# A vision layer with retention and eight experts: other orders on VectorE and GpSimd, and the first expert tiles' adds under opened counts

**Profiler page.** The page is one execution under the profiler, slowest core; times in us unless marked ns, Lnnn a source line. Parts: engine busy times, 40 slices in busy tenths (PEclk is TensorE's granted clock), DMA queues, the critical chain, the costliest instruction groups (busy, mean ns, idle before and its releaser), DMA issues. The chain is left out here.

```text
span 1490.6 us, 28965 instructions
## 1 busy us (share of the span) xinstructions
PE 1298.3 (87%) x8082; PEld 1136.6 (76%) x8083; DVE 1054.2 (71%) x2934; ACT 733.8 (49%) x1400; POOL 1036.0 (70%) x850
## 2 busy tenths in 40 slices
PE   5899999999999999999999943989999999999982
PEld 5688888888888888888888832878787777877772
DVE  3678888988898898889889874545555555555551
ACT  1224333242424334242423324868778888888871
POOL 1346677676766777676767673578888888888887
PEclk9899999999999999999999975989999999999996
DMA  4711222222222222222222245568888888888875
GB/s 163 265 43 67 92 76 87 83 91 72 88 86 77 91 80 87 80 95 72 84 90 77 71 154 203 115 121 146 146 146 145 145 145 146 146 146 146 146 116 64
DMA packets 99409, 167.34 MB, mean 112 GB/s; under 512 B 15360, under 2 KB 75568, under 8 KB 98992
## 3 DMA queue, kind: packets, MB, share of 16 engines
q0 software_dynamic: 53824, 73.47, 26.7%
q1 hardware_dynamic: 45552, 93.47, 20.3%
HBM read 67.13 MB, written 99.76 MB: 112 GB/s over the span
## 5 line engine op out<-in xcount | busy, mean ns | idle before, releaser
L1587 POOL DMA_INDIRECT out<-raw,row_of x288 | 445.8, 1548 | 123.9 <-issue 66.1
L1222 POOL DMA_INDIRECT records<-rec,place_of x256 | 255.6, 999 | 75.1 <-issue 73.3
L1415 PE MATMUL pair<-every,g_hi 128*128 x1152 | 230.9, 292 | 48.6 <-DVE y_full L1543 48.0
L718 ACT ACTIVATE kt_sb<-pair,key_scale 128x256 f32<-128x256 f32 x128 | 50.2, 475 | 411.6 <-PE pair L498 411.6
L1415 PEld LDWEIGHTS pair<-every,g_hi 128*128 128x128 f32 x1152 | 187.7, 195 | 76.8 <-issue 76.6
L1396 PE MATMUL pair<-x_hi,w_sb 128*128 128x512 f32 x576 | 198.6, 406 | 0.0
L1534 DVE TENSOR_TENSOR g_lo<-pair,g_hi 128x512 fp32r<-128x512 f32 x144 | 92.8, 686 | 128.6 <-ACT g_hi L1467 128.6
L1415 PE MATMUL pair<-every,g_lo 128*128 x576 | 165.7, 288 | 0.0
L1476 ACT ACTIVATE raw<-y_full,share 128x256 f32<-128x256 f32 x288 | 123.0, 497 | 55.7 <-DVE y_full L1543 55.4
L410 PE MATMUL pair<-a_hi,qkv_lo 128*128 128x512 f32 x256 | 105.1, 410 | 35.3 <-DVE z_sb L871 34.2
L531 PE MATMUL pair<-z_sb,q_sb 128*128 128x264 f32 x512 | 134.8, 386 | 0.0
(11 more groups left out here) (197 smaller groups left out, 3214.2 us busy)
## 6 DMA issues: line engine op xcount, KB each, us to landing
x_in<-records SPq DMA_DIRECT2D x72, 544.0 KB, 4.6
x_sb<-x_fm SPq DMA_DIRECT2D x32, 512.0 KB, 3.2
out<-r_sb SPq DMA_DIRECT2D x32, 512.0 KB, 3.0
records<-pad SPq DMA_DIRECT2D x15, 544.0 KB, 4.6
out<-raw,row_of POOLq DMA_INDIRECT x288
records<-rec,place_of POOLq DMA_INDIRECT x258, 2.4
raw<-w SPq DMA_DIRECT2D x16, 256.0 KB, 5.7
rope_sb<-rope SPq DMA_DIRECT2D x1, 2048.0 KB, 8.0
```

What stands on the lines that cost most here:

```text
L1222: pool.indirect_dma_start(records, bass.IndirectOffsetOnAxis(ap=place_of[:, j, n, c:c + 1], axis=0), rec[:, j, c, :], None).then_inc(scatt ...
L1415: mm = pe.matmul(dst, x[:, o, k, c * P:(c + 1) * P], w, start=(n == 0), stop=(n == 3 * KC - 1))
L1587: pool.indirect_dma_start(out, bass.IndirectOffsetOnAxis(ap=row_of[:, j, c:c + 1], axis=0), y_sb[:, j, c, :], None, compute_op=ALU.add).th ...
```

**Timings so far.**

| | before |
|---|---|
| median of 3 runs | 1490.98 us (1489.63 to 1491.25) |
| the profiled execution: its own time, its span | 1492.36 us, 1490.6 us |
| PE, DVE, ACT, POOL busy | 1298.3, 1054.2, 733.8, 1036.0 us |
| in 400 to 600 us (first stage): PE, DVE, ACT, POOL busy | 187.20, 175.88, 71.95, 138.57 us |
| in 1000 to 1200 us (second stage): PE, DVE, ACT, POOL busy | 184.19, 108.48, 161.79, 167.12 us |
| in 400 to 600 us: PE idle for `z_sb` of L871, for `by_sin` of L850 | 9.5 us in 8 waits, 3.3 us in 7 |
| in 400 to 600 us: DVE idle ahead of `by_cos`, for the keys' matmuls | 16.0 us in 8 waits, longest 2.3 |
| POOL idle ahead of the first add of the second stage | 23.8 us |

**Reference program.**

```python
h = patches(x + pos_emb) @ dense_w + dense_b          # (16, 1024, 256)
h = concat([cls_tok, h], axis=1)                      # (16, 1025, 256)
a = layernorm(h)
q, k, v = rope(a @ W_Q), rope(a @ W_K), a @ W_V
h = h + ((q @ k.T) * decay_mask(0.96875)) @ v         # causal retention
t = layernorm(h)
probs = softmax(t @ router_w.T)                       # 8 experts
share, experts = top_k(probs, 2)                      # shares scaled to sum 1
out = t
for e in range(8):
    out = out + combine[:, e] * (gelu(t @ w1[e] + b1[e]) @ w2[e] + b2[e])
h = h + out
```

**Change tried.** Three parts. (1) Each of the four `added` semaphores is opened to 16 by a small DMA to a scratch row, waited for by GpSimd at the head of the second stage; all counts are 16 higher, `has_round` with its two steps in the table goes, and tiles 1 to 4 too may ask for a count lower by 64. (2) The subtraction that makes the pixels' low half (`low_x`) goes from GpSimd, where it stood between the two rotations, to VectorE, where it stands at the head of each turn (and once ahead of the first turn, behind the class token's moments). (3) In VectorE's turn `take_shift` and the first two state updates come directly behind `masked`, then `low_a` and the rest of the updates, and `first_moments` goes to the end of the turn.

```diff
--- before.py
+++ after.py
@@ -61,6 +61,7 @@
 MOST = -(-TOKENS // W)
 SCATTERS = 16 * 2 * TILES
 ADDS = 16 * TILES
+OPENED = 16
 PADS = 16 * (NX - MIN_X + 2 + -(-(NX - MIN_X) // 2) + E)
 
 
@@ -208,7 +209,6 @@
         skipped = sb("skipped", [P, NX])
         real_expert = sb("real_expert", [P, NX])
         stays = sb("stays", [P, NX])
-        has_round = sb("has_round", [P, NX])
         adds_before_sb = sb("adds_before_sb", [P, NX])
         record_f = sb("record_f", [P, NX])
         end_of = sb("end_of", [P, E], I32)
@@ -832,6 +832,13 @@
                 dve.tensor_tensor(key_scale[:, j, :], first_rstd[:, j, :], first_rstd[:, j, :], ALU.mult)\
                     .then_inc(scale_done, 1)
 
+            def low_x(i, j):
+                dve.wait_ge(x_hi_done, own(i, j))
+
+                wait(dve, h0_mm, 2 * own(i, j, -1))
+                dve.tensor_tensor(x_lo[:, :, :], x_sb[:, :, :], x_hi[:, :, :].bitcast(F32), ALU.subtract)\
+                    .then_inc(x_lo_done, 1)
+
             def low_a(i, j):
 
                 wait(dve, q_mm, 2 * own(i, j, -1))
@@ -996,6 +1003,7 @@
             dve.memset(pad[:, :, :], 0.0).then_inc(pad_done, 1)
             dve.wait_ge(early_loaded, EARLY)
             take_moments(0, h0[:, 1, :, :], 1, 0)
+            low_x(0, 0)
             dve.wait_ge(router_mm, 1)
             dve.tensor_tensor(router_c[:, :, :], router_sb[:, :, :],
                               pair[3][:, 1, 0:E].unsqueeze(1).to_broadcast([P, KC, E]), ALU.subtract)\
@@ -1060,6 +1068,8 @@
             low_a(0, 0)
 
             def turn(i, j):
+                if lives(i, j, 1):
+                    low_x(image(i, j, 1), parity(j, 1))
                 if lives(i, j, 0):
                     rotate(i, j, 0)
                 if lives(i, j, -2):
@@ -1089,18 +1099,18 @@
                     places(both(i, j, -3), j)
                 if lives(i, j, 0):
                     masked(i, j)
-                if lives(i, j, 1):
-                    first_moments(image(i, j, 1), parity(j, 1))
-                if lives(i, j, 0):
-                    states(i, j, state_tiles(j)[:1])
                 if lives(i, j, -1):
                     take_shift(image(i, j, -1), parity(j, -1))
+                if lives(i, j, 0):
+                    states(i, j, state_tiles(j)[:2])
                 if lives(i, j, 1):
                     low_a(image(i, j, 1), parity(j, 1))
                 if lives(i, j, 0):
-                    states(i, j, state_tiles(j)[1:])
+                    states(i, j, state_tiles(j)[2:])
                 if lives(i, j, -2):
                     keep_ends(image(i, j, -2), j)
+                if lives(i, j, 1):
+                    first_moments(image(i, j, 1), parity(j, 1))
             schedule(dve, turn)
 
 
@@ -1167,12 +1177,9 @@
 
 
             step(dve.tensor_tensor(stays[:, 1:], expert_f[:, 1:], expert_f[:, :NX - 1], ALU.is_equal))
-            step(dve.tensor_scalar(has_round[:, :], adds_before_sb[:, :], float(ADDS), None, ALU.is_gt))
             steps_landed()
 
             step(dve.tensor_tensor(stays[:, 1:], stays[:, 1:], apart_x[:, 1:], ALU.max))
-            steps_landed()
-            step(dve.tensor_tensor(stays[:, 1:], stays[:, 1:], has_round[:, 1:], ALU.mult))
             steps_landed()
             step(dve.scalar_tensor_tensor(stays[:, 1:], stays[:, 1:], -float(ADDS), adds_before_sb[:, 1:], ALU.mult,
                                           ALU.add))
@@ -1192,13 +1199,6 @@
                 pool.wait_ge(var_done[which], turn_no + 1)
                 pool.tensor_tensor(dst[:, 0:tiles], var_eps[which][:, 0:tiles], half[:, 0:tiles], ALU.pow)\
                     .then_inc(rstd_done[which], 1)
-
-            def low_x(i, j):
-                pool.wait_ge(x_hi_done, own(i, j))
-
-                wait(pool, h0_mm, 2 * own(i, j, -1))
-                pool.tensor_tensor(x_lo[:, :, :], x_sb[:, :, :], x_hi[:, :, :].bitcast(F32), ALU.subtract)\
-                    .then_inc(x_lo_done, 1)
 
             def rotate(i, j, m):
 
@@ -1226,7 +1226,6 @@
 
             pool.wait_ge(half_set, 1)
             inverse_deviation(0, 1, 0, first_rstd[:, 1, :])
-            low_x(0, 0)
             pool.wait_ge(split_hi, 1)
             pool.tensor_tensor(qkv_lo[:, :], qkv_sb, qkv_hi[:, :].bitcast(F32), ALU.subtract).then_inc(qkv_split, 1)
 
@@ -1238,8 +1237,6 @@
             def turn(i, j):
                 if lives(i, j, 0):
                     rotate(i, j, 0)
-                if lives(i, j, 1):
-                    low_x(image(i, j, 1), parity(j, 1))
                 if lives(i, j, 0):
                     rotate(i, j, 1)
                 if first_turn(i, j):
@@ -1300,6 +1297,7 @@
         h_mm, gelu_done, g_hi_done, g_lo_done = sem("h_mm"), sem("gelu_done"), sem("g_hi_done"), sem("g_lo_done")
         y_mm, y_full_done, y_done = sem("y_mm"), sem("y_full_done"), sem("y_done")
         added = [sem(f"added{n}") for n in range(STEPS)]
+        opened = nc.dram_tensor("opened", [STEPS, P], F32, kind="Internal").ap()
 
         POOLS = 5
 
@@ -1366,7 +1364,7 @@
 
             schedule(sp, turn)
             for j in range(STEPS):
-                sp.wait_ge(added[j], ADDS * (NX // STEPS))
+                sp.wait_ge(added[j], OPENED + ADDS * (NX // STEPS))
 
         @block.tensor
         def _(pe):
@@ -1469,7 +1467,7 @@
             def weigh(i, j):
 
                 act.wait_ge(share_here, own(i, j))
-                wait(act, added[j], ADDS * i)
+                wait(act, added[j], OPENED + ADDS * i if lives(i, j, -STEPS) else 0)
                 for c in range(TILES):
                     if c % 2 == 0:
                         act.wait_ge(y_full_done, 2 * own(i, j, -1) + c // 2 + 1)
@@ -1519,7 +1517,7 @@
                 e = expert(dve, i, j)
                 dve.wait_ge(x_loaded[j], 16 * (i + 1))
                 wait(dve, y_done, own(i, j, -STEPS))
-                wait(dve, added[j], ADDS * i)
+                wait(dve, added[j], OPENED + ADDS * i if lives(i, j, -STEPS) else 0)
                 dve.sem_inc(apart, 1)
                 dve.tensor_copy(share[:, j, :].unsqueeze(2), x_in[:, j, :, bass.ds(AT_SHARE + e, 1)])
                 dve.tensor_copy(row_of[:, j, :].unsqueeze(2), x_in[:, j, :, AT_ROW:AT_ROW + 1].bitcast(U32))\
@@ -1571,15 +1569,20 @@
             for n in range(POOLS):
                 w_lo(pool, n).then_inc(w_lo_pool, 1)
 
+            for n in range(STEPS):
+                pool.dma_start(opened[n:n + 1, :], ident_sb[0:1, :]).then_inc(added[n], OPENED)
+            for n in range(STEPS):
+                pool.wait_ge(added[n], OPENED)
+
             def turn(i, j):
 
 
 
                 if lives(i, j, -2):
-                    pool.wait_ge(added[(j - 2) % STEPS], ADDS * (at(i, j, -2)[0] + 1))
+                    pool.wait_ge(added[(j - 2) % STEPS], OPENED + ADDS * (at(i, j, -2)[0] + 1))
                 if lives(i, j, -1):
-                    due = nc.values_load(adds_due[0:1, bass.ds(STEPS * i + j, 1)], engines=[pool.engine], min_val=1,
-                                         max_val=ADDS * (NX // STEPS))
+                    due = nc.values_load(adds_due[0:1, bass.ds(STEPS * i + j, 1)], engines=[pool.engine], min_val=OPENED,
+                                         max_val=OPENED + ADDS * (NX // STEPS))
                     pool.wait_ge(added[(j - 1) % STEPS], due)
                 pool.wait_ge(y_done, own(i, j))
                 pool.sem_inc(apart, 1)
@@ -1627,7 +1630,7 @@
         "numbers": np.broadcast_to(np.arange(NX, dtype=f32), (P, NX)),
         "odd_rows": np.where(np.arange(REC - D) == AT_ROW - D,
                              TOKENS + W + np.arange(W).reshape(P, TILES, 1), 0).astype(np.int32),
-        "adds_before": np.broadcast_to(((np.arange(NX) - 1) // STEPS + 1).astype(f32) * ADDS, (P, NX)),
+        "adds_before": np.broadcast_to(((np.arange(NX) - 1) // STEPS + 1).astype(f32) * ADDS + OPENED, (P, NX)),
     }
```

**Effect.** Change in run time: -2.3%.

The changed kernel takes 1457.07 us (median of 4 runs, 1456.36 to 1458.14) beside 1491.12 us (1489.63 to 1493.36) for the kernel before: a ratio of 0.9769, 95% interval 0.9755 to 0.9784, 34.1 us less. Its profiled execution took 1458.14 us, with a span of 1456.4 us.

The account below looks back on a forecast made before the run. The prediction took a TensorE-VectorE loop to bound the first stage and GpSimd's indirect adds the second. Its terms summed as 1491 - 14 - 12.7 + 1 - 0.4 = 1465 us, range 1448 to 1482.

Parts of the forecast that it names:

- The comparison and GpSimd's subtraction held each other off: First stage: VectorE's 128x32 comparison (2.30 us) and GpSimd's pixels_lo subtraction (2.36 us), begun side by side, delayed each other.
- The comparison falls to about 0.2 us, 2.1 us a turn: First stage, VectorE: with the subtraction gone from GpSimd, the comparison falls to about 0.2 us, minus 2.1 us a turn.
- VectorE pays 1.15 us for the subtraction: First stage: the subtraction moved to VectorE costs it 1.15 us, estimated from its 1.23 us by_cos of the same width.
- The new order gives part away: First stage: VectorE idles 2.2 us waiting for rstd; 2.43 us of moments and first state update now come behind it.
- Minus 0.2 us in turns with four state updates, minus 0.8 in those with three, minus 14 us in all: First stage, net change per turn by number of state updates: minus 0.5 us on average, 31 turns, minus 14 us.
- TensorE's own 24.3 us a turn does not bind: First stage: TensorE's own work of 24.3 us a turn does not limit the turn of about 25.9 us.
- GpSimd's four waits in the first tiles' adds go, minus 12.7 us: Second stage: four GpSimd waits for its own adds (13.9 us) go, every later add moves up, minus 12.7 us.
- The start loses about 1 us, the table gains 0.4: Start: about 1 us lost as VectorE waits for the first pixels; two table steps fewer give 0.4 us.
- The strongest case for slower: First stage: GpSimd's 1.3 us first_rstd holds off VectorE's subtraction 31 times, lengthening the rstd wait, 1500 us; slower 0.08.

**Why the prediction was right, and which terms were off.**

The changed kernel takes 1457.1 us where 1465 were predicted and the kernel before took 1491.1. The main cause of the gain is that an elementwise operation went away from GpSimd which had been holding VectorE off: the 31 turns of the first stage gave 21.0 of the 34 us. The other 14 came in the second stage, nearly all from the waits of its first tiles' adds. Of the 8 us by which the sum missed, 7 lie in the turns. In the kernel before, a 128x32 comparison of VectorE took 2.30 us, and ended as GpSimd's 2.36 us subtraction of the pixels ended; in the changed kernel it takes 0.19 us. Putting a subtraction of constants back in GpSimd's old place, with nothing waiting for it, brought the comparison back to 2.29 us and cost 61.7 us; moving the subtraction to VectorE and changing nothing else took the kernel from 1491.2 to 1458.3 us. The Trainium skill states the rule, in "SBUF — State Buffer", section "Who interferes with whom": a VectorE instruction with two SBUF inputs contends with a GpSimd instruction that reads SBUF, and the second to issue waits until the first is done. The traces here agree: in the kernel before and in the one with the subtraction of constants the comparison began 0.11 us after GpSimd's operation and took 2.30 and 2.29 us, and without that operation it took 0.19.

Point by point:

- *The comparison and GpSimd's subtraction held each other off.* Half right: only VectorE was held. GpSimd's subtraction took the same time in the kernel before when no comparison stood beside it, which changes nothing in the sum:

```profile
16.16 2.35 POOL L1200 TENSOR_TENSOR pixels_lo<-x_sb,pixels_hi 128x1024 fp32r<-128x1024 f32 x1 [1.84 <-ACT pixels_hi L697]
```

- *The comparison falls to about 0.2 us, 2.1 us a turn.* Right: 0.19 us; from the start of the key rotation to the end of the query rotation 9.06 us against 11.20.
- *VectorE pays 1.15 us for the subtraction.* Right: the record is 1.23 us, and the next operation starts 1.14 us after it.
- *The new order gives part away, since the shift waits 2.2 us for GpSimd's rstd.* Right in mechanism and size: 2.24 us of idle time, 7.27 us from the shift to the next key rotation where 7.35 was predicted for a turn with four updates. Exchanging the shift with the first two updates, and nothing else, took the changed kernel from 1457.1 to 1430.6 us. Put into the kernel before by itself, the new order is a loss, 1499.2 us against 1491.2.
- *Minus 0.2 us in turns with four state updates, minus 0.8 in those with three, minus 14 us in all.* This is the term that was mis-sized: 0.68 us a turn, 21.0 us. In steady turns the sum held nearly. Those with four updates went from 25.88 to 25.43 us, 0.45 less: up to the shift they became 2.26 us shorter instead of 2.1, and behind it 1.81 longer instead of 1.9. Those with three went from 25.75 to 25.05, 0.70 less. That is 0.57 us on average, or 18 us over 31 turns. The other 3 us come from turns outside this pattern: the third to fifth took 25.78, 26.49 and 26.13 us before, and take 24.55, 24.91 and 25.43 now; the last two, 25.75 and 26.03 us before, take 24.70 and 24.47; the first two together lost 0.3 us. One in the middle took 26.99 before. It took 25.76 in the kernel that changes only the counts and has the same first stage, so about 1 us of the 21.0 belongs to the one execution that was traced, which took 1492.4 us where the median is 1491.1. A sum taken from one turn doesn't see such turns.
- *TensorE's own 24.3 us a turn does not bind.* Right for this kernel; TensorE is busy for 676.7 of the 700 us from 100 to 800. It binds when the turn has come down to 24.38 us, in the kernel with the shift behind two updates, where it is busy for 696.4 of them.
- *GpSimd's four waits in the first tiles' adds go, minus 12.7 us.* Right: from the first add to the sixth tile's first add 37.07 us against 49.83, 12.76 less, and every later add moved with them. With the opened counts alone the kernel took 1475.9 us, 15.3 less. In the changed kernel the second stage gained 1.4 us beyond the 12.76, with adds of 1542 ns on average against 1548; 288 of them make 1.7 us. The difference goes with the counts: all four kernels with opened counts have 1541 or 1542 ns, the three without 1547 or 1548. Why an add became some 6 ns shorter, no run shows.
- *The start loses about 1 us, the table gains 0.4.* 0.85 us lost; 0.58 gained from the last key rotation to the end of the table, and 0.65 lost between it and the first add, which the prediction didn't have.

The strongest case for slower was that VectorE's new subtraction would be held off by `first_rstd`, a power that GpSimd takes of 128x4 numbers. The two do meet, but it is GpSimd that waits, where it has time. The changed kernel's two timelines, VectorE and then GpSimd:

```profile
450.39 1.23 DVE L839 TENSOR_TENSOR pixels_lo<-x_sb,pixels_hi 128x1024 fp32r<-128x1024 f32 x1 [0.32 <-issue]
```

```profile
450.59 1.93 POOL L1200 TENSOR_TENSOR first_rstd<-var_eps,half 128x4 f32<-128x4 f32 x1
...
453.96 1.30 POOL L1212 TENSOR_TENSOR k_sb<-by_cos,by_sin 128x512 f32<-128x512 f32 x1 [1.44 <-DVE by_sin L857]
```

GpSimd's power takes 1.93 us where the next one, of 477.21, takes 1.04 (there the step ahead of it was held, 0.65 us instead of 0.23), VectorE's record is the usual 1.23, and GpSimd still idles 1.44 us behind it.

The three parts alone gave minus 32.9 (subtraction), minus 15.3 (counts) and plus 8.0 us (order), minus 40.2 in sum, where all three together give minus 34. Beside the other two the order costs more than alone, some 14 us by these sums. The rows fit this reading: with the subtraction moved and the old order, the subtraction lies in a wait for the keys' matmuls, of which 0.61 and 0.45 us are left; with the new order that wait is already filled by the moments and one update, and 2.24 us stand idle ahead of the shift instead. The kernel with the counts and the subtraction but the old order wasn't run; by the sums it would take about 1443 us (an estimate).

**What to carry to other kernels.**

An operation's duration is evidence. In the kernel before, one comparison took 2.30 us and the next, of the same shape, 0.18, and the long one ended with a GpSimd operation beside it: the time was a wait that the profile counts as busy. It came off the turn when GpSimd's operation went, though GpSimd idled 3.98 us behind it. Before a step is pulled forward in an engine's list, look at what its input's producer is doing: here the shift was just in time behind 2.4 us of other work, and pulled ahead of that work it only stood waiting. And where a stage's first items wait for a count only because a count of zero isn't asked for, the count can be opened by a small transfer in idle time: here four waits of 3 to 4.7 us went, and since GpSimd is back to back afterwards, all of them came off the time.

**What the runs showed of the hardware.**

The hold works both ways, and the profile shows it as busy time on the engine that is held: VectorE's comparison at 2.30 us instead of 0.19, GpSimd's power at 1.93 us instead of 1.04. VectorE's operations with one input in PSUM were not held: the `by_cos` that started at 451.53 us in the changed kernel, while that power still ran (to 452.52), took its usual 1.22 us. The Trainium skill has the same distinction in "SBUF — State Buffer", section "Who interferes with whom": a VectorE instruction with at most one SBUF input, outside the two-port modes, does not contend with GpSimd. The trace agrees, 1.22 us beside GpSimd as without it. It agrees for an operation with one SBUF operand too: the changed kernel's statistics took 1.40 us beside GpSimd's rotation of the queries, and 1.40 (at 473.96) with no such operation beside them. VectorE's row and then GpSimd's:

```profile
462.29 1.40 DVE L803 BATCH_NORM_STATS2 stats<-h 128x6 f32<-128x256 f32 x4
```

```profile
461.91 1.29 POOL L1213 TENSOR_TENSOR q_sb<-by_cos,by_sin 128x512 f32<-128x512 f32 x1
```

Holds are left in the changed kernel. Beside GpSimd's rotation of the keys (453.96 to 455.26, then 455.21 to 456.48) VectorE's 128x32 subtraction takes 0.78 us and ends at 455.30, where the comparison of the same shape takes 0.19, and a cast of 128x8 numbers takes 0.62 us and ends at 456.51, where one of 128x32 takes 0.18. In the kernel before, a copy of 128x8 numbers took 2.31 us beside GpSimd's subtraction of the pixels (51.67 to 54.07) and ended at 54.10; in the changed kernel it takes 0.17. The cast and the copy read one operand, so VectorE can be held with one too. What the holds that are left cost was not measured.

```profile
454.52 0.78 DVE L934 TENSOR_TENSOR below<-lg,top 128x32 f32<-128x32 f32 x1
...
455.89 0.62 DVE L940 CAST idxf<-idx 128x8 f32<-128x8 uint32 x1
...
457.10 0.18 DVE L951 CAST taken<-hits 128x32 bf16<-128x32 f32 x1
```
